# A graph network layer: 50 stores of 125 nodes in place of 53 of 120, and groups of two units with 96 destinations in place of three with 128

### What does this kernel compute?

```python
def layer0(x, bases, W_pre, b_pre, W1, b1, W2, b2, src, dst):
    h = gelu(x @ W_pre + b_pre)
    aggr = segment_sum(h[src] * bases, dst, num_segments=n)
    x = x + aggr
    return x + gelu(gelu(x @ W1 + b1) @ W2 + b2)

def layer1(x, src, dst, W_lin, b_lin, W_root, b_root):
    deg = segment_sum(ones, dst, num_segments=n)
    dinv = rsqrt(maximum(deg, 1.0))
    h = x @ W_lin.T + b_lin
    agg = segment_sum(h[src] * (dinv[src] * dinv[dst])[:, None], dst, num_segments=n)
    return relu(agg + x @ W_root.T + b_root)

x = layernorm(x + layer0(x, ...))
x = layernorm(x + layer1(x, ...))
```

### What was edited?

Stores hold 125 nodes instead of 120, so there are 50 of them, 25 spans of 250 and 10 sets of 625 nodes, all equal. Counts of a pair of windows that lies across two stores are kept with two copies. In a set, the node of partition p and tile t is now 5p + t, so that one partition reads and writes five neighbouring rows; the turning of `sumT` is marked as a transpose and reads it with a step of five, and so do the matmuls that add the last counts. The separate sums in `upper` are added by VectorE and no longer through a matmul with the identity. A set's last counts are loaded with one transfer for each source tile. Groups have two units and a window of 96 destinations (the ten single units at the end 64). The credit after the builds goes from 16 to 14, and `LEAST` gets three stages.

```diff
-GU = 3
+GU = 2
-WIDE = 52
+WIDE = 78
-WIN = 128
+WIN = 96
+
+NARROW = 64
-GP = 12
-GD = GP * 2 * WD
-STORES = -(-PAIRS // GP)
+GW = 25
+GD = GW * WD
+STORES = N_NODES // GD
-CREDIT = (11.0, 16.0)
-LEAST = (8, 2)
-SETS = (0, 5, 10, 15, 20, 24, 29, 34, 39, 44, 49, 53)
-FINALS = len(SETS) - 1
+CREDIT = (11.0, 14.0)
+
+LEAST = ((124, 8), (ALL_UNITS - 12, 4), (ALL_UNITS, 2))
+ST = 5
+SN = ST * GD
+FINALS = STORES // ST
+
+ROWS = (slice(0, GD // 16 * 16), slice(GD // 16 * 16, GD))
...
+def reach(g):
+
+    return WIN if g < WIDE else NARROW
...
-                    next_piece(u, LEAST[u > ALL_UNITS - 12])
+                    next_piece(u, next(n for until, n in LEAST if u < until))
...
+    order += [("take", e) for e in range(SPANS) if apart[e] is not None]
...
         def by_rows(tab, c):
-            nodes = set_nodes(c)
...
+            return tab[set_nodes(c), :].rearrange("(p t) d -> p t d", t=WD)
...
             def load_last(c):
-                cols = slice(FINE[CUTS - 2 if c < EAGER else CUTS - 1] * GD, NT * GD)
-                sp.dma_start(last_counts[c], counts_hbm[SETS[c]:SETS[c + 1], :, cols].rearrange("h b n -> b h n")
-                             ).then_inc(s_load[c], 16)
+                first = FINE[CUTS - 2 if c < EAGER else CUTS - 1]
+                for a in range(NT - first):
+                    sp.dma_start(last_counts[c][:, a].rearrange("p (h n) -> p h n", n=GD),
+                                 counts_hbm[c * ST:(c + 1) * ST, :, (first + a) * GD:(first + a + 1) * GD].rearrange(
+                                     "h b n -> b h n")).then_inc(s_load[c], 16)
...
             def keep_pair(m):
+                if k_last == k:
+                    act.copy(counts[:, k % 2, :, i * WD:(i + 2) * WD].rearrange("p a (w n) -> p w a n", w=2), counted
+                             ).then_inc(s_kept, 1)
+                else:
+                    act.copy(counts[:, k % 2, :, i * WD:], counted[:, 0])
+                    act.copy(counts[:, k_last % 2, :, 0:WD], counted[:, 1]).then_inc(s_kept, 1)
...
+            def take(e):
+
+                total = sumT[0:D, e * DN:e * DN + DN]
+                dve.wait_ge(s_dense, len(runs))
+                dve.wait_ge(s_base, CUTS)
+                dve.tensor_tensor(total, total, upper[:, (e - SPLIT) * DN:(e - SPLIT) * DN + DN], ALU.add
+                                  ).then_inc(s_taken, 1)
...
                 for j, k in enumerate(sizes(u)):
-                    last = pe.matmul(seg[g % 2][0:D + 1, 0:WIN], msg[0:k, u % MS, j, :], onehot[0:k, u % MS, j, :],
+                    last = pe.matmul(seg[g % 2][0:D + 1, 0:reach(g)], msg[0:k, u % MS, j, :],
+                                     onehot[0:k, u % MS, j, 0:reach(g)],
...
             def turn_set(n, c):
                 if n < FINALS:
                     pe.wait_ge(s_dense, len(runs))
+                    pe.wait_ge(s_add, GROUPS)
                     pe.wait_ge(s_base, chunks_of(c))
...
-                for t in range(tiles):
-                    k = SETS[c] + t
-                    last = pe.matmul(set_bank(c)[0:GD, t * (D + 1):(t + 1) * (D + 1)],
-                                     sumT[:, k * GD:(k + 1) * GD], ident[0:D + 1, 0:D + 1], start=(t == 0),
-                                     stop=(n >= FINALS and t == tiles - 1))
...
+                nodes = sumT[:, set_nodes(c)].rearrange("d (p t) -> d t p", t=WD)
+                for t in range(WD):
+                    last = pe.matmul(set_bank(c)[0:GD, t * (D + 1):(t + 1) * (D + 1)], nodes[:, t],
+                                     ident[0:D + 1, 0:D + 1], start=(t == 0), stop=(n >= FINALS and t == WD - 1),
+                                     is_transpose=True)
...
             def add_counts(c, f):
-                for t in reversed(range(tiles)):
-                    m = min(GD, N_NODES - (SETS[c] + t) * GD)
+                stores = ST if f == CUTS - 1 else min(2 * EAGER_SPANS - c * ST, ST)
+                rows = stores * GW
+                for t in reversed(range(WD)):
                     for i in range(FINE[f], FINE[f + 1]):
+                        block = last_counts[c][:, i - first, 0:stores * GD].rearrange("s (k t) -> s t k", t=WD)
                         for part in range(3):
-                            last = pe.matmul(set_bank(c)[0:m, t * (D + 1):t * (D + 1) + D],
-                                             last_counts[c][:, t, (i - first) * GD:(i - first) * GD + m],
-                                             parts[:, i, part, :], start=False,
+                            last = pe.matmul(set_bank(c)[0:rows, t * (D + 1):t * (D + 1) + D],
+                                             block[:, t], parts[:, i, part, :], start=False,
```

More of the change, by code:

```diff
@@ L84 @@
 BUILD_STEP = 0.65
-CREDIT = (11.0, 16.0)
-LEAST = (8, 2)
-SETS = (0, 5, 10, 15, 20, 24, 29, 34, 39, 44, 49, 53)
-FINALS = len(SETS) - 1
+CREDIT = (11.0, 14.0)
[4 more added lines that the diff above has]
+ROWS = (slice(0, GD // 16 * 16), slice(GD // 16 * 16, GD))
 EAGER = 5
-EAGER_SPANS = SETS[EAGER] // 2
-LOADED = (0, 1, 2, 3, 7, 4, 5, 6, 10)
+EAGER_SPANS = EAGER * ST // 2
+LOADED = (0, 1, 2, 3, 7, 4, 5, 6)
 LOAD_AT, LOAD_STEP = 116, 4
 assert REM > 0 and UT * D <= 512 and EARLY <= GS and NW * WD == N_NODES
-assert NT % CT == 1 and len(TAILS) == 1 and SETS[-1] == STORES and SETS[EAGER] % 2 == 0
+assert NT % CT == 1 and len(TAILS) == 1 and STORES == FINALS * ST and STORES % 2 == 0 and ST * GW == GD and STORES * GD == N_NODES
 assert CUTS - 1 == next(c for c in range(CUTS) if FINE[c] == NT - 2) and FINE[CUTS - 2] == NT - 4
@@ L128, in tiles_of_cut, with last_pair_of @@
     return FINE[c + 1] - FINE[c]
+def last_pair_of(k):
+    return (k * GW + GW - 1) // 2
 def span_end(e):
-    return min(DN * e + DN, N_NODES)
+    return DN * e + DN
 def span_chunk(e):
@@ L192, in pick @@
             ready = span_chunk(e) < known or e >= SPLIT
-            if ready and stored[min(2 * e + 1, STORES - 1)] + 4 <= u:
+            if ready and stored[2 * e + 1] + 4 <= u:
                 gain = FINE[upto(e)] - FINE[summed[e]]
@@ L238, in schedule @@
                 order.append(("pair", pairs[i]))
-                if pairs[i] == PAIRS - 1 or pairs[i] % GP == GP - 1:
-                    stored[pairs[i] // GP] = u + 1
+                for k in range(STORES):
+                    if last_pair_of(k) == pairs[i]:
+                        stored[k] = u + 1
             if credit >= CT:
@@ L353, in build @@
         onehot = sb("onehot", [P, MS, UT, WIN])
-        rooms = {c: room for room, sets in ((counts_raw[:], (0, 1, 2, 3, 7)), (hots_raw[:], (4, 5, 6, 10)),
+        rooms = {c: room for room, sets in ((counts_raw[:], (0, 1, 2, 3, 7)), (hots_raw[:], (4, 5, 6)),
                                             (edg[:].rearrange("p s j d -> p (s j d)"), (8, 9)))
@@ L363, in build @@
             tiles = 2 * tiles_of_cut(CUTS - 1) if c < EAGER else tiles_of_cut(CUTS - 1)
-            words = (SETS[c + 1] - SETS[c]) * tiles * GD // 2
+            words = ST * tiles * GD // 2
             at = taken_up.get(id(rooms[c]), 0)
             taken_up[id(rooms[c])] = at + words
-            last_counts.append(rooms[c][:, at:at + words].bitcast(BF16).rearrange("p (h n) -> p h n", n=tiles * GD))
+            last_counts.append(rooms[c][:, at:at + words].bitcast(BF16).rearrange("p (a k) -> p a k", k=SN))
         colsT = sb("colsT", [D + 1, CN])
@@ L394, in build @@
         dst_f = sb("dst_f", [P, UT])
-        extent = sb("extent", [P, 6])
+        extent = sb("extent", [P, 8])
         worst = sb("worst", [1, 4])
@@ L439, in build @@
         s_dense = sem("s_dense")
+        s_taken = sem("s_taken")
         s_load = [sem(f"s_load{c}") for c in range(FINALS)]
@@ L534, in run_before @@
             return max((v for v in range(r) if bank_of(v) == bank_of(r)), default=None)
+        late_spans = [e for e in range(SPANS) if apart[e] is not None]
+        assert all(e * DN >= (FINALS - 1) * SN for e in late_spans)
+        taken_in = sum(1 for v in runs if v[3] is not None) + len(late_spans)
         def set_nodes(c):
-            return slice(SETS[c] * GD, min(SETS[c + 1] * GD, N_NODES))
+            return slice(c * SN, (c + 1) * SN)
         def chunks_of(c):
             return sum(1 for f in range(CUTS) if FINE[f] * P < set_nodes(c).stop)
-        def is_apart(k):
-            return apart[k // 2] is not None
         def tiles_in(c, cuts=FINE):
@@ L562, in out_before @@
         def out_before(n, c):
-            whole = 16 * (len(range(c % ZS, FINALS, ZS)) + (c % ZS == (FINALS - 1) % ZS))
-            return n // FINALS * whole + 16 * (c // ZS)
+            each = 16 * len(ROWS)
+            return each * (n // FINALS * len(range(c % ZS, FINALS, ZS)) + c // ZS)
         def back_count(n, c):
-            whole = len(range(c % GS, FINALS, GS)) + (c % GS == (FINALS - 1) % GS)
-            return 16 * (n // FINALS * whole + c // GS + 1 + (c == FINALS - 1))
```

(87 more changed lines are left out.)

33 lines of the change are left out of this document (16 added, 17 removed).

### Where does the old version spend its time?

The page is one execution under the profiler, slowest core; times in us unless marked ns, Lnnn a source line. Parts: engine busy times, 40 slices in busy tenths (PEclk is TensorE's granted clock), DMA queues, the critical chain, the costliest instruction groups (busy, mean ns, idle before and its releaser), DMA issues.

```text
span 1152.6 us, 21617 instructions
## 1 busy us (share of the span) xinstructions
PE 946.5 (82%) x7839; PEld 823.8 (71%) x7839; DVE 727.5 (63%) x1409; ACT 482.2 (42%) x825; POOL 840.8 (73%) x922
## 2 busy tenths in 40 slices
PE   6745776767677968987988999989999799699896
PEld 6744453444455846876878888889999799599896
DVE  8177977777687678677686766734345543445655
ACT  2303866666555675666655666520000000101116
POOL 7787777777777777777777777777777777777413
PEclk9777979878778988999999999999999889899998
DMA  8532877566565786888888899898888778588623
GB/s 226 157 113 61 295 258 252 188 195 231 189 208 199 234 287 230 284 262 289 277 289 272 279 294 327 278 300 268 265 255 269 212 204 255 129 239 218 172 78 92
DMA packets 191922, 262.99 MB, mean 228 GB/s; under 512 B 70370, under 2 KB 169698, under 8 KB 184834
## 3 DMA queue, kind: packets, MB, share of 16 engines
q1 hardware_dynamic: 164528, 218.27, 58.7%
q0 software_dynamic: 26992, 42.82, 14.3%
q10 hardware_dynamic: 290, 0.45, 0.1%
HBM read 174.44 MB, written 87.00 MB: 227 GB/s over the span
## 4 chain that ended last, share of the span: by engine, by line
PE 42%; POOL 29%; issue 12%; DVE 10%; ACT 4%; DMA 2%; DVEq 1%; ACTq 0%; POOLq 0%
POOL gath L848 26%; PE bank_q L1476 25%; PE seg L1416 7%; ACT counts_raw L935 3%; POOL gath L827 3%; DVE hots_raw L1322 3%; PE bank_q L1447 2%; DMA gath<-table_h,srcs 2%; PE bank_q L1558 1%; DVE hots_raw L1320 1%; PE bank_b L1447 1%; DVE msg L1227 1%; PE bank_a L1376 1%; PE seg L1558 1%; DVE onehot L1211 1%
## 5 line engine op out<-in xcount | busy, mean ns | idle before, releaser
L848 POOL DMA_INDIRECT gath<-table_h,srcs x791 | 781.7, 988 | 241.1 <-issue 238.7
L1476 PE MATMUL bank_q<-piece_raw,early_late 128*96 128x240 bf16 (+1 forms) x3735 | 405.4, 263 | 5.1 <-DVE sumT L1342 2.6
L1476 PEld LDWEIGHTS bank_q<-piece_raw,early_late 128*96 128x96 bf16 x3735 | 379.8, 123 | 10.4 <-DVE sumT L1342 3.0
L935 ACT CAST counts_raw<-bank_q 128x490 bf16<-128x490 f32 x417 | 275.0, 708 | 156.9 <-PE bank_q L1447 150.7
L1416 PE MATMUL seg<-onehot,msg 128*97 128x128 f32 x1662 | 238.4, 297 | 78.2 <-DVE msg L1227 45.0
L1416 PEld LDWEIGHTS seg<-onehot,msg 128*97 128x97 f32 x1662 | 214.3, 182 | 96.7 <-issue 65.3
L1447 PE MATMUL bank_q<-hots_raw 128*128 128x245 bf16 x834 | 162.5, 290 | 46.9 <-ACT counts_raw L935 35.9
L1227 DVE TENSOR_TENSOR msg<-gath,edg 128x480 f32<-128x480 f32 x166 | 108.4, 653 | 120.4 <-DMA gath<-table_h,srcs 109.7
L935 ACT CAST counts_raw<-bank_b 128x490 bf16<-128x490 f32 x208 | 147.4, 709 | 88.0 <-PE bank_b L1447 87.1
L1322 DVE TENSOR_TENSOR hots_raw<-counters,kb 128x1960 bf16<-128x1960 bf16 (+1 forms) x157 | 182.2, 1160 | 0.0
L1447 PEld LDWEIGHTS bank_q<-hots_raw 128*128 128x128 bf16 x834 | 71.4, 103 | 106.9 <-ACT counts_raw L935 70.2
(11 more groups left out here) (190 smaller groups left out, 626.3 us busy)
## 6 DMA issues: line engine op xcount, KB each, us to landing
counts_hbm<-counts_raw SPq DMA_DIRECT2D x53, 1470.0 KB
piece_raw<-counts_hbm SPq DMA_DIRECT2D x260, 240.0 KB
edg<-in_edge SPq DMA_DIRECT2D x166, 240.0 KB
gath<-table_h,srcs POOLq DMA_INDIRECT x791
piece_raw<-counts_hbm SPq DMA_DIRECT2D x50, 120.0 KB
piece_raw<-counts_hbm SPq DMA_DIRECT2D x26, 180.0 KB
counts_raw<-counts_hbm SPq DMA_DIRECT2D x4, 600.0 KB, 5.8
table_h<-stage SPq DMA_DIRECT2D x12, 192.0 KB, 2.6
```

What stands on the lines that cost most here:

```text
L848: pool.indirect_dma_start(gath[0:k, u % GS * UT + j, :], None, table[0], bass.IndirectOffsetOnAxis(ap=srcs[0:k, t:t + 1], axis=0)).then_in ...
L935: act.copy(counts[:, k % 2, :, i * 2 * WD:(i + 1) * 2 * WD].rearrange("p a (w n) -> p w a n", w=2), pair_bank(m)[:, 0:2 * KC].rearrange("p ...
L1476: mm = pe.matmul(sums(r)[0:D, 0:n], parts[:, FINE[c] + i, part, :], rows, start=(first and runs[r][3] is None and i == 0 and part == 0), s ...
```

### How long did it take before?

| | |
|---|---|
| median of 3 runs | 1152.88 us (1152.79 to 1154.04) |
| the profiled execution's own time | 1154.41 us, span 1152.6 us |
| PE busy | 946.5 us (82%), 7839 matmuls |
| PEld busy | 823.8 us (71%) |
| DVE busy | 727.5 us (63%) |
| ACT busy | 482.2 us (42%) |
| POOL busy | 840.8 us (73%), 922 instructions |
| chain, by engine | PE 42%, POOL 29%, issue 12%, DVE 10%, ACT 4%, DMA 2% |
| DMA | 191922 packets, 262.99 MB; 70370 packets under 512 B |

### What was expected?

GpSimd's gathers were taken to set the pace until 1082.9 us, so only the 70 us tail could move. The sum was 1152.9 - 4.5 - 4 + 0.5 = 1144.9 us; predicted 1145 us, range 1138 to 1154.

### Did it help?

Slower: a run takes 3.4% more time than it did.

The changed kernel took 1193.48 us (median of 8, 1188.3 to 1196.75) against 1153.43 us for the kernel before in the same comparison (median of 8, 1152.44 to 1155.85). The ratio is 1.0342, 95% interval [1.0324, 1.0361]: slower by 40 us. The prediction was 1145 us, range 1138 to 1154, faster.

What follows compares the result with a forecast made beforehand.

Steps and rivals of the forecast that it cites:

- The failed step: Stationary tiles of the sets on TensorE: step-two weights took 103 ns for 128 columns, so no slow read was expected.
- strongest counter-case: Count sums on TensorE: step-five loads at double 55 ns, 450 of them adding 25 us, ending at 1170 us; slower: 0.12.
- The last gather ends at 1082.9 us, and this point stays: GpSimd's gather loop: the number of gathers is unchanged, so the last still ends at 1082.9 us.
- the 4.5 us that were counted ahead of the sets: TensorE's tail: no stub span, shorter segment matmuls and earlier pending sums save 5 us, less 0.5 us for wider sums.
- -4 us in them: Sets: cheaper transposes, the eleventh set's work spread out and separate sums added on VectorE save about 4 us.
- 0.5 us behind: End of the kernel: the last set has five tiles, not four, adding 0.5 us behind it.
- Five true transposes: Turning of a set on TensorE: 0.8 us for five, from 0.33 us for two; 0.25 us less in each of ten sets.

### Why was the prediction wrong?

**The main cause: stationary tiles read with a step of five elements.** With every read of a set made dense again and the rest of the change kept, the kernel (with dense sets, as it is called below) took 1150.03 us instead of 1193.48 us: 43 us, more than the whole loss of 40 us. A count sum, the matmul that adds the last counts to a set (125 stationary columns, 96 moving ones), takes 57 ns dense at the upper clock and 142 to 144 ns with the step; 450 x 86 ns = 39 us. The turnings of `sumT` add some 3 us. In the changed kernel they took 1.17 us for each of the last five sets, in the kernel with dense sets 0.59 us; in the first five sets, at the lower clock for the most part, the step cost only 0.3 us in all. With the count sums alone made dense the kernel took 1157.65 us, with the turnings alone 1191.98 us (one run each).

**The failed step: stepped reads were priced at nothing, because "weights read with a step of two elements took 103 ns, no sign of a slow read".** The row was read rightly but carried too far: it shows two elements, and the change reads with five. Read at steps of 2, 3, 4 and 5 in one kernel, the same 30 sums took 1.80, 2.60, 3.46 and 4.34 us against 1.72 us dense. Two is just below where the price begins. The prediction had named this very case as its strongest counter-case, at double the price, 25 us, and put it aside; that guess was short too, as the price was 2.5 times the dense one, or 39 us.

**The low clock made little of the loss.** From 1104 us to the end the granted clock of the changed kernel was 0.5, which invites the reading that the clock made the tail slow. But with only two sets stepped, the one that ran wholly at the upper clock took 4.30 us and the other, at the lower, 4.26 us. The stepped reads set the pace at either level. They also keep the clock down: with the turnings dense and the sums stepped, the clock was at its upper level when the sums began at 1107.39 us, and it fell at 1110.2 us with TensorE never idle in between; with dense sums in their place it came back after a fall. The fall at 1104 us itself, ahead of the first count sum, was not brought about by the step, as the kernel with dense sets has it too (at 1099.8 us).

**"The last gather ends at 1082.9 us, and this point stays": off by 1 to 7 us.** The number of gathers did stay, but with 96 destinations the last one ended between 1083.6 and 1089.8 us in six profiled kernels, at 1088.3 us in the changed kernel, against 1082.9 us before and 1081.8 us with dense sets and the old groups of 128 destinations. The 791 gathers of the changed kernel took 995 ns in the mean, those of the kernel before 988: 791 x 7 ns = 5.5 us. In those six kernels the mean clock from 1000 to 1080 us was 0.86 to 0.93, and 1.00 in the two with 128 destinations. What delays the gathers was not isolated. In the changed kernel this ate the 4.5 us that were counted ahead of the sets: from the last gather to the first turning it took 19.3 us before and 14.5 us after, but the start moved by 5.4 us.

**The rest of the sum came out near in total, not term by term.** It was -4.5 us ahead of the sets, -4 us in them and 0.5 us behind, -8 us in all. The kernel with dense sets gained 5.5 us (ratio 0.9952 [0.993, 0.9974]), with the old groups of 128 destinations as well 9.4 us (0.9919 [0.9905, 0.9934]). In the one profile of the latter, of its fastest run, the turning of the sets began 6.2 us earlier than before, and from there to the end it took 45.1 us instead of 50.4 us, so both terms were set rather low. In the profile of the kernel with dense sets the turning began 2.6 us earlier and the rest took 50.4 us again, with later gathers and a clock at its lower level from 1099.8 to 1110 us. Five true transposes were expected at 0.8 us; without a step they took 0.59 us at the upper clock, against 1.09 us for the five tiles before, while those of the changed kernel, with the step, took 1.17 us in the late sets and gained nothing. Whether the narrow groups cost anything stays open. By the two ratios it is 4 us, but the intervals overlap, and the kernel with narrow groups and sets at steps of 2 to 5 took 1148.52 us, an estimated 1143.2 us without its stepped sums, no slower than the 1146.54 us with the old groups.

### What carries over to other kernels?

A layout that gives each partition neighbouring rows to write must be paid for by whoever reads across it; here TensorE's reads of its stationary tiles paid some 40 us. What the longer output runs bring was not measured by itself; whatever it is, it did not make up for this, as the kernel with dense sets writes 384-byte rows again and is 43 us faster. When a row of the trace is used to clear a suspected cost, it must be at the size in question: a step of two says nothing of a step of five. A low clock beside slow matmuls should be tested by running the suspect once amid dense work, as its price at the upper clock shows whether the clock matters to it.

### What did the runs show of the hardware that was not expected?

- Stationary bf16 tiles of 125 columns cost about 29 ns for each element of step at the upper clock (87, 115 and 145 ns at 3, 4 and 5). At a step of 2 they cost 60 ns, about the dense 57 ns. At a step of 5 the price is the same at the lower clock (4.26 us for 30 against 4.30 us).
- Float32 transposes with a step of five (20 bytes) took 224 ns each at the upper clock (1.12 us for five) and 118 ns dense.
- Stepped reads brought the clock down although TensorE was never idle: it fell at 1110.2 us, 2.8 us after the stepped sums of the kernel with dense turnings began, and at 1133.2 us behind the first stepped set of the kernel with only two of them.
- Less work on TensorE did not show as a gain. With the segment matmuls at 198.5 us instead of 238.4 us, the mean clock from 1000 to 1080 us was 0.88 instead of 1.00. In the kernel with dense sets it fell at 1099.8 us, after 1.6 us of idleness ahead of the turning, and the first 60 count sums took 4.94 us; with the old groups as well it stayed up, and they took 3.46 us. In two of the six profiles with narrow windows it stayed up through the first turnings too, after the same 1.6 us, so the width alone does not decide it; what does stays open.
